# Attention on one Trainium2 core: the last four heads of the weighted sums spread over all four column tiles

## What was changed

The four last heads go one to each column tile, in every key tile, with all of its keys and 56 query columns. The sums then lie in 4 blocks of 56 columns; the copies, the gathers and the constants `own` and `total` follow `NBLK`. The width of the value tile grows from 160 to 168, so that the 32-column slice of head 15 stays inside it.

```diff
--- before.py
+++ after.py
@@ -23,8 +23,8 @@
 HG = 4
 GQ = HG * NQ
 VC = DH + 1
-NBLK = 5
-VW = 160
+NBLK = 4
+VW = 168
 PK = 97
 NST = 4
 NA = 4
@@ -597,9 +597,8 @@
                 for t in range(4):
                     mm(ps[32 * t:32 * t + 32, 4, 0:3 * NQ], vpair[:, e, 3 * VC * t:3 * VC * t + 32], probT[0:NQ, e, 3 * NQ * t:3 * NQ * (t + 1)], start=True, stop=True)
                 for t in range(4):
-
-                    keys, h = slice(0, 32) if t < 2 else slice(32, NQ), 12 + 2 * (t % 2)
-                    last = mm(ps[32 * t:32 * t + 32, 4, 3 * NQ:5 * NQ], vpair[keys, e, VC * h:VC * h + 32], probT[keys, e, NQ * h:NQ * (h + 2)],
+                    h = 12 + t
+                    last = mm(ps[32 * t:32 * t + 32, 4, 3 * NQ:4 * NQ], vpair[:, e, VC * h:VC * h + 32], probT[0:NQ, e, NQ * h:NQ * (h + 1)],
                               start=False, stop=True, skip_group_check=True)
                 last.then_inc(sa_av, 1)
 
@@ -768,10 +767,10 @@
                 for t in range(4):
                     mm(ps[32 * t:32 * t + 32, 4, 0:3 * NQ], val[e][:, kt, 3 * VC * t:3 * VC * t + 32], probT[:, kt % PTS, 3 * NQ * t:3 * NQ * (t + 1)],
                        start=kt == 0, stop=kt == KT - 1)
-                for i in range(2):
-                    t, h = 2 * (kt % 2) + i, 12 + 2 * i
-                    last = mm(ps[32 * t:32 * t + 32, 4, 3 * NQ:5 * NQ], val[e][:, kt, VC * h:VC * h + 32], probT[:, kt % PTS, NQ * h:NQ * (h + 2)],
-                              start=False, stop=kt >= KT - 2, skip_group_check=True)
+                for t in range(4):
+                    h = 12 + t
+                    last = mm(ps[32 * t:32 * t + 32, 4, 3 * NQ:4 * NQ], val[e][:, kt, VC * h:VC * h + 32], probT[:, kt % PTS, NQ * h:NQ * (h + 1)],
+                              start=False, stop=kt == KT - 1, skip_group_check=True)
                 last.then_inc(av_sum, 1)
 
             def cross_batch(layer, g, kinds, earlier=False):
@@ -1683,7 +1682,7 @@
     own, total = np.zeros((P, NBLK, P), f), np.zeros((P, NBLK, P), f)
     for k in range(NBLK):
         for t in range(4):
-            head, i = (3 * t + k, k) if k < 3 else (12 + 2 * (t % 2) + k - 3, k - 3)
+            head, i = (3 * t + k, k) if k < 3 else (12 + t, 0)
             for s in range(DH):
                 own[32 * t + VC * i + s, k, DH * head + s] = 1
                 total[32 * t + VC * i + DH, k, DH * head + s] = 1
```

## The computation

```python
def mha(q_in, k_in, v_in, ...):            # Lq = 56; Lk = 56 (self) or 1500 (cross)
    Q = (q_in @ qw + qb).reshape(Bq, Lq, H, DH)     # H = 16, DH = 8
    K = (k_in @ kw + kb).reshape(Bq, Lk, H, DH)
    V = (v_in @ vw + vb).reshape(Bq, Lk, H, DH)
    scores = jnp.einsum('bqhd,bkhd->bhqk', Q, K) / np.sqrt(DH)
    attn = jax.nn.softmax(scores, axis=-1)
    out = jnp.einsum('bhqk,bkhd->bqhd', attn, V).reshape(Bq, Lq, D)
    return out @ ow + ob
```

## The kernel as it stood

| what | busy us (share) | instructions |
|---|---|---|
| TensorE matmuls | 937.0 (87%) | 8712 |
| TensorE weight loads | 539.3 (50%) | 8712 |
| VectorE | 629.0 (58%) | 1163 |
| ScalarE | 550.7 (51%) | 753 |
| GpSimd | 434.9 (40%) | 280 |
| L769, sums of twelve heads | 145.6, 318 ns each | 2304 |
| L773, sums of the last four heads | 107.7, 259 ns each | 1152 |
| L784 and L789, gathers within a batch | 12.8 and 12.6 | 30 and 30 |
| TensorE in the chain of waits | 70% of the span | |

### One profiled run, no edit

How to read it: one execution, slowest core, us unless ns; L and a number is a source line. 1 busy time by engine, 2 the same in 40 slices (tenths; PEclk the granted TensorE clock), 3 DMA queues, 4 the chain that set the end, 5 groups by cost and what they waited for, 6 DMA issues and landing times.

```text
span 1079.2 us, 22819 instructions
## 1 busy us (share of the span) xinstructions
PE 937.0 (87%) x8712; PEld 539.3 (50%) x8712; DVE 629.0 (58%) x1163; ACT 550.7 (51%) x753; POOL 434.9 (40%) x280
## 2 busy tenths in 40 slices
PE   3776587788799999997898999999779699999996
PEld 1454453443266666654433666665444256666653
DVE  5766547544876777713547666664153576676622
ACT  2466633252255555555432667665554346666653
POOL 4534224454458888540514343434023133344100
PEclk9876788799699999998997999999999779999998
DMA  5555441100102332240101322125010102232100
GB/s 166 210 167 145 133 177 58 43 1 1 43 31 73 84 85 56 59 158 7 38 21 35 89 72 71 47 65 193 2 43 1 43 30 73 72 91 65 44 1 9
DMA packets 33119, 75.56 MB, mean 70 GB/s; under 512 B 5577, under 2 KB 17961, under 8 KB 32425
## 3 DMA queue, kind: packets, MB, share of 16 engines
q1 hardware_dynamic: 31912, 68.67, 22.7%
q0 software_dynamic: 1152, 6.14, 1.5%
HBM read 40.77 MB, written 6.37 MB: 44 GB/s over the span
## 4 chain that ended last, share of the span: by engine, by line
PE 70%; DVE 15%; ACT 8%; issue 4%; DMA 3%; POOL 0%; DVEq 0%; ACTq 0%; SPq 0%; POOLq 0%
PE ps L758 13%; PE ps L769 10%; PE ps L726 9%; PE ps L773 5%; PE ps L440 4%; DMA val<-in_ctxN 3%; DVE partmax L1360 3%; PE ps L442 3%; PE ps L441 3%; PE ps L563 3%; ACT probT L1061 1%; PE ps L866 1%; ACT qdst L1054 1%; PE ps L784 1%; PE ps L503 1%
## 5 line engine op out<-in xcount | busy, mean ns | idle before, releaser
L1061 ACT ACTIVATE probT<-ps 125x896 f32<-125x896 f32 x288 | 264.3, 918 | 185.9 <-PE ps L758 185.3
L1360 DVE TENSOR_REDUCE partmax<-ps 128x1 f32<-128x500 f32 x504 | 308.3, 671 | 79.5 <-PE ps L726 79.4
L758 PE MATMUL ps<-qdst,kst 97*125 97x224 f16 x1152 | 172.8, 273 | 2.4 <-ACT qdst L1054 2.4
L726 PE MATMUL ps<-kh,qdh 128*128 128x500 f16 x504 | 160.3, 397 | 10.2 <-DVE partmax L1360 8.2
L769 PE MATMUL ps<-probT,val 125*32 125x168 f32 x2304 | 145.6, 318 | 3.8 <-ACT probT L1061 3.8
L758 PEld LDWEIGHTS ps<-qdst,kst 97*125 97x125 f16 x1152 | 112.0, 137 | 49.1 <-issue 25.0
L1565 POOL TENSOR_TENSOR qdh<-mask,qh 128x896 f16<-128x896 f16 x24 | 45.1, 1880 | 185.7 <-PE ps L726 139.8
L773 PE MATMUL ps<-probT,val 125*32 125x112 f32 x1152 | 107.7, 259 | 0.0
L769 PEld LDWEIGHTS ps<-probT,val 125*32 125x32 f32 x2304 | 48.8, 108 | 91.0 <-issue 76.1
L1591 POOL TENSOR_TENSOR qsl<-mask,ql 128x896 f16<-128x896 f16 x24 | 45.5, 1896 | 97.2 <-ACT probT L1012 96.3
L1560 POOL TENSOR_TENSOR qdst<-mask,q 96x896 f16<-96x896 f16 x24 | 45.1, 1880 | 83.4 <-PE ps L758 75.9
(11 more groups left out here) (273 smaller groups left out, 1524.5 us busy)
## 6 DMA issues: line engine op xcount, KB each, us to landing
ctx<-in_ctxT SPq DMA_DIRECT2D x24, 750.0 KB, 6.2
kst<-kh SPq DMA_DIRECT2D x192, 93.8 KB, 2.1
kst<-kl SPq DMA_DIRECT2D x96, 93.8 KB, 2.1
val<-in_ctxN SPq DMA_DIRECT2D x8, 750.0 KB
normed_context<-ropek POOLq DMA_DIRECT2D x8, 750.0 KB, 4.5
ctx<-normed_context SPq DMA_DIRECT2D x8, 750.0 KB, 4.0
wb<-in_w SPq DMA_DIRECT2D x1, 2053.5 KB, 15.8
wa<-in_w SPq DMA_DIRECT2D x1, 1932.0 KB, 11.4
```

What stands on the lines that cost most here:

```text
L726: mm(ps[:, ring(r), 0:NC], rows, kh[n.parity][:, chunk * NC:(chunk + 1) * NC], start=True, stop=True).then_inc(m_sum, 1)
L758: last = mm(ps[0:KP, 2 * (kt % 2) + j // 2, (j % 2) * GQ:(j % 2 + 1) * GQ], kst[e][:, j, kt * KP:(kt + 1) * KP], qdst[e][:, j, :, :].rearr ...
L1061: A(probT[:, kt % PTS, :].rearrange("p (s c) -> p s c", s=2), ps[0:KP, 2 * (kt % 2):2 * (kt % 2) + 2, 0:2 * GQ], ACT.Exp, scale=SCALE).the ...
L1360: nc.vector.tensor_reduce(partmax[:, u * CH + chunk:u * CH + chunk + 1], ps[:, 8 - RING + r % RING, 0:NC], AX.X, ALU.max).then_inc(m_read, 1)
```

## On the chip

The edit saved 2.9% of the run time.

The changed kernel takes 1052.93 us (median of 4 runs, 1047.05 to 1056.79) against 1083.13 us before (4 runs); the ratio is 0.9711, with a 95% interval of 0.9671 to 0.9752. It is faster, by 30.2 us, where 1053 us was predicted. The profiled execution has a span of 1050.7 us.

The account below looks back on a forecast made before the run. TensorE was taken to bound the kernel, with 70% of the chain of waits. Cross-attention's 18 us, self-attention's 3.6 us and the gathers' 11 us made 33 us off; with 3 us given back, 1053 us, range 1041 to 1070 us.

Parts of the forecast that it names:

- the main reason: Last four heads' sums in cross-attention: columns per column tile count, not records; halving them saves 0.06 to 0.095 us.
- the number of records: Rival in cross-attention: each extra small record costs 36 ns, about 1098 us in all; slower by over 0.3% had 0.09.
- The term per key tile: Cross-attention: each key tile 0.075 us shorter, 21.6 us over 288 key tiles.
- The discount for the batch boundaries: Cross-attention: ScalarE and VectorE hold the chain a sixth of the time, so about 18 of 21.6 us reach the end.
- VectorE's maxima: Key tiles: maxima and ScalarE's exponentials get less room, so 3 us come back.
- 18 + 5 - 3 = 20 us: Cross-attention: 18 us from key tiles, 5 us from gathers within batches, 3 us given back to VectorE and ScalarE.
- Self-attention: Last heads' group in self-attention falls from 0.32 to 0.17 us, saving 3.6 us over 24 batches.
- The gathers: Every gather loses one block in five, together about 11 us, all on TensorE.

## Afterwards

### Why the prediction was right in its total, and where it was wrong

The forecast was 1053 us and the kernel took 1052.93 us; the direction, the size and the main reason hold, but several terms of the sum missed and cancelled.

- **Main cause.** In each of the 288 key tiles of cross-attention the last four heads' sums ran as four records of 112 columns on two column tiles and now run as eight records of 56 columns on four. Their part of the chain of waits fell from 0.19 to 0.10 us, and the three cross-attentions became 20.2 us shorter. With the old two matmuls of 112 columns per key tile put back there alone, the cross-attentions grew again by 18.5 us. With four narrow matmuls per key tile on only two column tiles, records and widths as in the changed kernel, they took 549.8 us, like the 548.9 us of the old matmuls, and the kernel 1061.0 against 1061.8 us. So it is the columns streamed by the fullest column tile that cost, as the prediction read from the start times, and not the number of records. The Trainium skill, "TensorEngine Tiling (Array Packing)", section "Key Properties", says that different tiles execute weight loads and matmuls in parallel; the trace agrees, with eight records starting within 0.07 us on four tiles.
- **The term per key tile was a little too small.** The prediction took 0.075 us off each key tile. The group's part of the chain fell by 0.09 us, and where nothing else sets the length a key tile became 0.085 us shorter (12.2 us in 144 of them).
- **The discount for the batch boundaries held.** The prediction let five sixths of the key tiles' saving reach the end, because ScalarE and VectorE hold the chain at the batch boundaries. In the 18 batches that are neither first nor last in their layer, the first and last key tiles, two of twelve, gave 0.1 us in sum: 0.5 us in the first cross-attention, where the chain of such a batch never left TensorE before, while in the other two they became 0.2 us longer each.
- **VectorE's maxima took about what was forecast.** The prediction gave 3 us back to the other engines. The third and fifth key tiles of those 18 batches, where TensorE waits for banks whose score maxima VectorE is still reading, gave 0.4 us instead of 36 x 0.085 = 3.1 us. When the maxima ran over 400 of 500 columns, 567 instead of 672 ns each, the cross-attentions became another 9.9 us shorter, 8.4 us of it in these 36 key tiles. That is more than the change could have given there: the maxima set their length before the change too, when the weight load in the fifth had already waited 0.45 us for VectorE. The Trainium skill, same page, section "PSUM Bottleneck", warns that after a speed-up of TensorE by tiling the emptying of PSUM may become the limit; the trace agrees for these two key tiles in twelve, which kept their 2.38 and 2.44 us to 0.01 us.
- **How the sum for cross-attention came out.** Forecast, with the gathers inside it, were 18 + 5 - 3 = 20 us, and 20.2 us were measured. The larger saving per key tile made up for two shortfalls: the gathers (below), and the first batches of the three layers, which gave 0.8 us in sum for their 36 key tiles, where the forecast's 0.075 us and its discount make 2.3 us.
- **Self-attention: right reason, size missed, gain spent.** The forecast was 3.6 us from a group of 0.32 us that would take 0.17 us. It took 0.10 us, 1.6 us per layer. But the second self-attention, wholly at 2.4 GHz before, met 1.2 GHz for 10 us and took 24.0 instead of 21.1 us. So the sum over three layers is 0.2 us. The prediction had no term for the clock.
- **The gathers.** The forecast of 11 us priced all of them as if on the path. The first full gather fell by 1.5 us as forecast, and the last tiled ones by 0.8 us each instead of 0.6 us. Within the batches, where 5 us were forecast, a fifth matmul put back cost 4.0 us in the three last batches. With all of them put back the kernel took 1058.6 us, 5.7 or 10.7 us over the two medians of the changed kernel.
- **What stays open.** The medians of the changed kernel, 1052.93 and 1047.88 us in two sessions, differ by 5 us, while all its stages behind the first layer repeat to 0.1 us; the first layer took 203.8 and 199.3 us in their profiles. So the agreement to 0.1 us is luck. It isn't settled how much of the changes of clock between the stages is the change's own doing: the changed kernel had 189 and 182 us at the lower clock in its two profiles, the kernel with the old sums in cross-attention 162 us, the kernel before 166 us. How much the kernel before would gain from shorter maxima was not run either.

### What to carry to other kernels

Where matmuls fill only a 32-column strip, count the streamed columns of the fullest column tile, not the instructions: four narrow matmuls on four tiles cost half of two wide ones on two. Before adding up such a saving, look key tile by key tile for what else sets the length: here the first and last of each batch and two that wait for VectorE, four of twelve, gave next to nothing, and eight gave the full 0.085 us. A chain of waits that stays on one engine can hide a wait for another: before the change it stayed on TensorE through a key tile that VectorE's maxima held at 2.44 us, and only shortening the maxima showed it. Judge an effect of a few microseconds by its stage and the clock of that stage, since the total moves by as much with the clock alone.

### What the runs showed of the hardware

- In self-attention the old matmuls of two heads each cost 0.32 us for the eight records of 112 columns, though each column tile had the same 112 columns as in cross-attention, where the group cost 0.19 us. In self-attention they read 32 and 24 key rows, after sums over all 56 rows, and the first of them started 227.27 - 226.85 = 0.42 us after the group before, not 0.32 us. With all 56 rows the group takes 0.10 us. So the change of row shape goes with a start 0.1 us later in each batch; no run changed the row shape alone. The Trainium skill, "TensorEngine Tiling (Array Packing)", section "Key Properties", says that a change of tiling mode drains TensorE; the start delayed by 0.1 us agrees.

Timeline of the kernel before for that group:

```profile
226.85 0.49 PE L598 MATMUL ps<-probT 56*32 56x168 f32 x8
227.27 0.39 PE L602 MATMUL ps<-probT 32*32 32x112 f32 x8
```

- An untouched first layer took 196.2 to 203.8 us in the seven profiles of the changed kernel and its variants and 204.0 us in that of the kernel before, with 65.4 to 82.5 us at the lower clock: 8 us of a 1050 us kernel that no edit made.
